# Attention and a binarised FFN: two programs with a barrier become one program per engine

**Profile.** How to read it: one execution, slowest core, us unless ns; L and a number is a source line. 1 busy time by engine, 2 the same in 40 slices (tenths; PEclk the granted TensorE clock), 3 DMA queues, 4 the chain that set the end, 5 groups by cost and what they waited for, 6 DMA issues and landing times.

```text
span 2720.1 us, 92190 instructions
## 1 busy us (share of the span) xinstructions
PE 2686.5 (99%) x38720; PEld 1566.2 (58%) x38720; DVE 2332.4 (86%) x2751; ACT 2260.7 (83%) x2726; POOL 505.0 (19%) x533
## 2 busy tenths in 40 slices
PE   9999999999999999999999999999999999989998
PEld 8888888744444444444444444444444444447887
DVE  7444444389999999999999999999999999979998
ACT  5333333399999999999999999999999999975665
POOL 1000000011111111111111111111111111115665
PEclk9999999999999999999999999999999999999999
DMA  6555555568686777868677686777868677655553
GB/s 231 191 194 192 186 186 186 197 145 167 132 173 137 167 154 153 171 126 175 137 161 166 139 172 133 168 153 154 172 127 175 137 165 159 141 137 187 190 188 136
DMA packets 244281, 446.23 MB, mean 164 GB/s; under 512 B 18626, under 2 KB 133314, under 8 KB 241732
## 3 DMA queue, kind: packets, MB, share of 16 engines
q0 software_dynamic: 55008, 200.30, 39.4%
q1 hardware_dynamic: 179108, 222.61, 25.6%
q10 hardware_dynamic: 9792, 17.83, 1.7%
HBM read 122.43 MB, written 117.96 MB: 88 GB/s over the span
## 4 chain that ended last, share of the span: by engine, by line
PE 78%; issue 1%; DVE 0%; ACT 0%; DMA 0%; POOL 0%; SPq 0%; ACTq 0%; POOLq 0%; DVEq 0%
PE banks L637 34%; PE banks L669 33%; PE banks L1021 6%; PE banks L690 2%; PE banks L1010 1%; PE banks L1003 1%; PE banks L1017 1%; PE banks L1004 0%; ACT y L1039 0%; DVE partial L835 0%; DMA den_in<-scratch_den 0%; DVE stats L1084 0%; DVE clipped L1108 0%; ACT L1035 0%; POOL res L985 0%
## 5 line engine op out<-in xcount | busy, mean ns | idle before, releaser
L780 ACT ACTIVATE probs<-banks 128x1024 f32<-128x1024 f32 x2048 | 1877.7, 1815 | 4.8 <-PE banks L637 4.8
L637 PE MATMUL banks<-score_rows 97*32 97x512 f16 x16384 | 1257.7, 382 | 3.9 <-POOL den_in L595 3.9
L669 PE MATMUL banks<-probs,v_keys 128*32 128x256 f32 x16384 | 1248.8, 379 | 0.5 <-ACT probs L780 0.5
L835 DVE TENSOR_TENSOR partial<-partial,probs 128x1024 f32<-128x1024 f32 x896 | 1038.7, 1220 | 0.0
L669 PEld LDWEIGHTS banks<-probs,v_keys 128*32 128x32 f32 x16384 | 504.9, 110 | 411.5 <-ACT probs L780 0.9
L637 PEld LDWEIGHTS banks<-score_rows 97*32 97x32 f16 x16384 | 342.7, 95 | 520.0 <-ACT probs L780 430.8
L609 POOL DMA_DIRECT2D total<-partial x382 | 328.8, 862 | 1546.6 <-DVE partial L835 1490.2
L831 DVE TENSOR_TENSOR partial<-probs 128x1024 f32<-128x1024 f32 x384 | 453.4, 1221 | 11.3 <-ACT probs L780 2.6
L356 DVE TENSOR_TENSOR qk_lo<-banks,qk_hi 128x512 f16<-128x512 f32 x128 | 88.4, 690 | 241.5 <-ACT qk_hi L311 241.5
L311 ACT ACTIVATE qk_hi<-banks 128x512 f16<-128x512 f32 x128 | 76.0, 595 | 185.1 <-PE banks L228 185.1
L228 PE MATMUL banks<-xT_hi,w_hi 128*128 128x512 f32 x512 | 197.5, 390 | 0.0
(11 more groups left out here) (95 smaller groups left out, 2078.6 us busy)
## 6 DMA issues: line engine op xcount, KB each, us to landing
total<-partial POOLq DMA_DIRECT2D x382, 512.0 KB, 6.4
scratch_q_raw<-qk_raw SPq DMA_DIRECT2D x16, 1024.0 KB, 5.7
scratch_k_raw<-qk_raw SPq DMA_DIRECT2D x16, 1024.0 KB, 5.7
scratch_v<-v_out SPq DMA_DIRECT2D x16, 1024.0 KB, 5.2
score_rows<-scratch_q_hi SPq DMA_DIRECT2D x128, 128.0 KB, 3.3
score_rows<-scratch_k_hi SPq DMA_DIRECT2D x128, 128.0 KB, 3.7
v_keys<-scratch_v SPq DMA_DIRECT2D x64, 256.0 KB, 5.3
scratch_attn<-wf_scaled SPq DMA_DIRECT2D x64, 256.0 KB
```

Of the source, the lines that this page charges most:

```text
L637: last = nc.tensor.matmul(scores_of(phase, unit)[part, i, :], k_rows[:, h, keys], q_rows[:, h, qb * BLK:(qb + 1) * BLK], start=True, stop= ...
L669: last = nc.tensor.matmul(banks[rows, out_bank(qb), cols], v_keys[:, kt, rows], probs[:, kt % P_RING, h, cols], start=(kt == 0 and part == ...
L780: nc.scalar.activation(probs[:, kt % P_RING, heads, :], scores_of(it % SLOTS, qb * UNITS + u), ACT.Exp, scale=SCALE / GAIN ** 2).then_inc( ...
L835: nc.vector.tensor_tensor(into, into, probs[:, kt % P_RING, heads], ALU.add).then_inc(a_sum[pair], 1)
```

**Old kernel.**

| | before |
|---|---|
| median of 3 runs | 2722.1 us (2721.2 to 2722.92) |
| the profiled execution's own time | 2722.26 us |
| its span | 2720.1 us |
| PE busy | 2686.5 us (99%) |
| DVE busy | 2332.4 us (86%) |
| ACT busy | 2260.7 us (83%) |
| POOL busy | 505.0 us (19%) |
| chain: PE L637 / PE L669 / PE L1021 | 34% / 33% / 6% |

**Reference program.**

```python
x = L0_attn_x                                   # (4, 2048, 512) float32
q, k, v = (heads(x @ W.T) for W in (Wq, Wk, Wv))   # 16 heads of 32
attn = softmax(q @ k.T / sqrt(32)) @ v
x = layernorm(x + attn)
w = (weights >= 0) * 2.0 - 1.0                  # (512, 512)
f = clip((x @ w.T) * scale + bias, -100.0, 100.0)
x = layernorm(x + f)
```

**Modification.**

`normalise_and_ffn` no longer has a block: it returns its parts as functions, and the block of `attend` calls them. Its buffers lie over attention's (five slots of the `probs` ring, the rows of q and k, `v_out`), guarded by `wait_for_buffers`; the banks of its PSUM tiles change. The first block is loaded after the stores of the last item's second block, the second block among the last stores. Step 0 stands on TensorE ahead of the last tile's values and on VectorE ahead of its additions; steps 1 and 2 stand ahead of the last denominators and of their copy. The last denominators go to bank 3, and TensorE waits for their copy before step 3. ScalarE runs one square root on a constant after its last exponential.

```diff
@@ attend, SP
-        def finish_stores():
+        def last_stores():
             for h in range(2):
-                sp.wait_ge(a_store[h], (LAST * QB // 2) * 32 + 32)
-            attn_first, den_first, first_in = first
-            sp.dma_start(attn_first[:], dram["attn"][0, :, 0:BLK].rearrange("(c p) t -> p c t", p=P)).then_inc(first_in, 16)
-            sp.wait_ge(a_const, 5)
-            sp.dma_start(den_first[0:H, :], dram["den"][0:H, 0:BLK]).then_inc(first_in, 16)
+                sp.wait_ge(a_store[h], (LAST * QB // 2) * 32 + 32 + 32)
+            last_stage.load_first(sp)
+            store(LAST, QB - 2)
+            last_stage.load_second(sp)
+            store(LAST, QB - 1)
...
         for h in range(2):
             sp.wait_ge(a_store[h], ITEMS * QB // 2 * 32 + 32)
+        last_stage.load_rest(sp)
@@ attend, GpSimd
+        last_stage.wait_for_buffers(pool)
+        last_stage.rest(pool, last_stage.pool_step, 0)
@@ attend, TensorE
-                    last = nc.tensor.matmul(banks[rows, out_bank(qb), cols], ones[:], part[:, h, cols],
+                    last = nc.tensor.matmul(banks[rows, 3 if split else out_bank(qb), cols], ones[:], part[:, h, cols],
...
+                    if it is LAST and qb == QB - 1 and kt == KT - 1 and half == 0:
+                        pe.wait_ge(a_prob, ITEMS * ITEM_UNITS - 2 + SLOTS)
+                        pe.wait_ge(a_dout, ITEMS * QB - 1 + 2)
+                        last_stage.pe_step(0, 0)
                     values(it, qb, kt, half)
...
             else:
+                pe.wait_ge(a_out, ITEMS * QB)
+                last_stage.pe_step(0, 1)
+                last_stage.pe_step(0, 2)
                 for piece in range(len(DEN_TILES)):
                     denominators(it, QB - 1, piece)
+                pe.wait_ge(a_dout, ITEMS * QB + 2)
...
+        last_stage.rest(pe, last_stage.pe_step, 3)
@@ attend, ScalarE
         for it in range(ITEMS):
             item(it)
+        last_stage.act_table(act)
+        last_stage.wait_for_buffers(act)
+        last_stage.rest(act, last_stage.act_step, 0)
+        last_stage.wait_for_outputs(act)
@@ attend, VectorE
+                    if st == ITEMS * QB - 1 and kt == KT - 1:
+                        last_stage.wait_for_buffers(dve)
+                        last_stage.dve_step(0, 0)
...
         copy_out(ITEMS * QB - 1, 1)
+        last_stage.dve_step(0, 1)
+        last_stage.dve_step(0, 2)
         copy_den(ITEMS * QB - 1, 1)
+        last_stage.rest(dve, last_stage.dve_step, 3)
@@ normalise_and_ffn
+    LAST_BLOCK = ITEMS * QB - 1
+    FREE_TILES = KT - 2
+    def slot(i):
+        return shared.probs[:, i]
+    rows32 = early.rows16[:].bitcast(FP32).rearrange("p s h t -> p (s h t)").rearrange("p (k d) -> p k d", d=D)
+    ident3 = shared.ident
...
+    x_in = [early.v_out[:], slot(0)]
+    attnT = [sb("attnT0", [P, DC, BLK], FP32)[:], slot(1)]
+    attn, res1 = slot(2)[:, 0:2], slot(2)[:, 2:4]
+    clipped, res2 = slot(3)[:, 0:2], slot(3)[:, 2:4]
+    y2 = slot(4)
+    yT_hi, yT_lo = early.yT_hi, early.yT_lo
+    y = rows32[:, Y_SLOTS:2 * Y_SLOTS]
...
     def aT_bank(s):
-        return banks[:, s % 2, :]
+        return banks[:, 4 + s % 2, :]
...
     def ffn_bank(s):
-        return banks[:, 4 + s % 2, :]
+        return banks[:, s % 2, :]
...
-    block = ctx.enter_context(nc.Block())
+    def wait_for_buffers(engine):
+        engine.wait_ge(shared.a_pv, LAST_BLOCK * KT + FREE_TILES + P_RING)
+        for pair in range(2):
+            engine.wait_ge(shared.a_sum[pair], LAST_BLOCK * KT + FREE_TILES + P_RING)
...
+    def load_first(sp):
+        sp.wait_ge(f_const, 3)
+        load_rows(sp, 0, 0, 0, 0)
+
+    def load_second(sp):
+        wait_for_buffers(sp)
+        load_rows(sp, 1, 0, BLK, 1)
...
+    def act_table(act):
+        act.wait_ge(f_const, 1)
+        nc.scalar.activation(root[:], eps[:], ACT.Sqrt)
```

More of the change, by code:

```diff
@@ L15 @@
 from concourse import mybir
+from collections import namedtuple
 from contextlib import ExitStack
@@ L404, in _, with attend @@
                                     ALU.mult, ALU.add).then_inc(early.s_qrow, 1)
-def attend(nc, ctx, dram, banks, ffn, first, early):
+def attend(nc, ctx, dram, banks, ffn, shared, early, last_stage):
     wf_scaled = ffn[4]
@@ L471, in scores_of, with den_bank @@
         return banks[:, 2 * slot:2 * slot + 2, :]
+    def den_bank(st):
+        return 3 if st == ITEMS * QB - 1 else out_bank(st % QB)
     def out_bank(qb):
@@ L580, in _ @@
                 store(it, QB - 1)
-            for qb in range(QB):
+            for qb in range(QB - 2):
                 store(LAST, qb)
-            finish_stores()
+            last_stores()
         for h in range(2):
             sp.wait_ge(a_store[h], ITEMS * QB // 2 * 32 + 32)
+        last_stage.load_rest(sp)
     @block.gpsimd
@@ L594, in _ @@
         pool.wait_ge(a_const, 1)
-        nc.gpsimd.memset(first[1][:], 0.0).then_inc(a_const, 4)
+        last_stage.pool_constants(pool)
         pool.sem_inc(m_max, 2)
@@ L620, in _ @@
         pe.sem_inc(a_pv, P_RING)
+        last_stage.pe_credits(pe)
         pe.sem_inc(a_den, 2 * len(DEN_TILES))
@@ L764, in _ @@
         act.sem_inc(a_dout, 2)
+        last_stage.act_credits(act)
         def item(it):
@@ L813, in copy_den @@
             dve.wait_ge(a_store[parity], (st - parity) * 16 + 32)
-            nc.vector.tensor_copy(den_sb[:, parity, :], banks[:, out_bank(parity), :]).then_inc(a_dout, 1)
+            nc.vector.tensor_copy(den_sb[:, parity, :], banks[:, den_bank(st), :]).then_inc(a_dout, 1)
         def item(it, first):
@@ L843, in _, with normalise_and_ffn @@
         copy_out(ITEMS * QB - 1, 1)
+        last_stage.dve_step(0, 1)
+        last_stage.dve_step(0, 2)
         copy_den(ITEMS * QB - 1, 1)
-def normalise_and_ffn(nc, ctx, dram, x, ffn, first, banks, out):
+        last_stage.rest(dve, last_stage.dve_step, 3)
+Stage = namedtuple("Stage", "load_first load_second load_rest pool_constants wait_for_buffers rest pool_step pe_credits pe_step "
+                            "act_credits act_table act_step wait_for_outputs dve_credits dve_step")
+def normalise_and_ffn(nc, ctx, dram, x, ffn, shared, early, banks, out):
     wf_hi, wf_lo, bias_ones, bias_rows, _ = ffn
@@ L860, in normalise_and_ffn @@
     Y_SLOTS = 8
-    ident3 = sb("ident3", [P, P], FP32)
+    LAST_BLOCK = ITEMS * QB - 1
[4 more added lines that the diff above has]
+    ident3 = shared.ident
     eps = sb("eps", [P, 1], FP32)
-    x_in = sb("x_res", [P, 2, TPB, D], FP32)
-    attnT = [first[0], sb("attnT1", [P, DC, BLK], FP32)]
-    den_in = [first[1], sb("den_in1", [P, BLK], FP32)]
+    root = sb("root", [P, 1], FP32)
+    x_in = [early.v_out[:], slot(0)]
+    attnT = [sb("attnT0", [P, DC, BLK], FP32)[:], slot(1)]
+    den_in = [sb(f"den_in{k}", [P, BLK], FP32) for k in range(2)]
     rden = sb("rden", [P, 2, H], FP32)
[L867 to L874, removed]
+    attn, res1 = slot(2)[:, 0:2], slot(2)[:, 2:4]
[3 more added lines that the diff above has]
+    y = rows32[:, Y_SLOTS:2 * Y_SLOTS]
     stats = sb("stats", [P, 2, 2, 6], FP32)
@@ L882, in normalise_and_ffn @@
     f_const = sem("f_const")
-    f_den = sem("f_den")
-    f_in = [first[2], sem("f_in1")]
+    f_in = [sem(f"f_in{k}") for k in range(2)]
     f_x = [sem(f"f_x{k}") for k in range(2)]
@@ L924, in tile, with rest @@
         return r * PERIOD + (j - lag), (j - lag) % PERIOD
-    def all_steps(engine, step):
-        for j in range(PERIOD):
+    def rest(engine, step, start):
+        for j in range(start, PERIOD):
             step(0, j)
@@ new lines, in normalise_and_ffn, with load_x, load_rows @@
+    sp, pool, pe, act, dve = nc.sync, nc.gpsimd, nc.tensor, nc.scalar, nc.vector
+    def load_x(sp, b, k):
+        sp.dma_start(x_in[k], x[bass.ds(b, 1)].rearrange("o p t d -> p (o t) d")).then_inc(f_x[k], 16)
+    def load_rows(sp, b, batch, column, k):
+        src = dram["attn"][bass.ds(batch, 1), :, bass.ds(column, BLK)]
+        sp.dma_start(attnT[k], src.rearrange("o (c p) t -> p (o c) t", p=P)).then_inc(f_in[k], 16)
+        src = dram["den"].rearrange("(n h) t -> n h t", n=N)[bass.ds(batch, 1), :, bass.ds(column, BLK)]
+        sp.dma_start(den_in[k][0:H, :], src.rearrange("o h t -> (o h) t")).then_inc(f_in[k], 16)
+        load_x(sp, b, k)
@@ L954, in _, with load_rest @@
+    def load_first(sp):
[4 more added lines that the diff above has]
+        load_rows(sp, 1, 0, BLK, 1)
+    def load_rest(sp):
         with sp.Fori(0, ROUNDS - 1) as r:
-            blocks = [sp.snap(r * 2 + 1 + i) for i in range(2)]
-            batches = [sp.snap((r * 2 + 1 + i) // QB) for i in range(2)]
-            columns = [sp.snap((r * 2 + 1 + i) % QB * BLK) for i in range(2)]
+            blocks = [sp.snap(r * 2 + 2 + i) for i in range(2)]
+            batches = [sp.snap((r * 2 + 2 + i) // QB) for i in range(2)]
+            columns = [sp.snap((r * 2 + 2 + i) % QB * BLK) for i in range(2)]
@@ L958, in _, with pool_constants @@
```

(189 more changed lines are left out.)

85 lines of the change are left out of this document (4 added, 81 removed).

**After the run.** About level: a run takes 0.28% less time than it did.

| | before | after |
|---|---|---|
| median, 12 runs each, on the same chips | 2722.77 us | 2715.58 us (2714.49 to 2716.19) |
| ratio, 95% interval | | 0.9972 (0.9964 to 0.998) |
| span of the profiled execution | 2720.1 us | 2713.9 us |
| PE busy | 2686.5 us | 2686.4 us |
| first FFN product, begins and ends | 2458.52, 2461.32 | 2452.09, 2455.24 |

A forecast was written before the change was run, and what follows sets the result against it. TensorE was taken to bound both attention and FFN, so only the seam shrinks: the first FFN product starts near 2447 rather than 2458, 11 us earlier, with the 64 steps as before, giving 2711.5 us, range 2707 to 2717.

The forecast's parts named there:

- Only the seam matters: Between attention and FFN: TensorE sets the end on both sides, neither stage gets shorter, and the change acts between them.
- The order of waits up to the last denominators: Seam: additions end near 2432.7, output copy 2433.4, y 2436.5; then transposes 1.1, denominators 3.6, copy 0.7, to 2442.
- the landing of x: Seam of the kernel before: x's arrival takes 6.3 us of the chain; after the change loads land before attention ends.
- What comes behind the copy: TensorE after the denominators' copy: steps 3 and 4 take about 5 us, first FFN product starts near 2447, not 2458.
- the two rounds of transposes: Steps 3 and 4, with attn and y, before the first FFN product: about 5 us, against 5.7 before.
- The low clock: First FFN product: if it meets TensorE's clock still low (granted 0.50 in the seam), about 1 us is lost.
- The way to the other side: FFN on VectorE, thin margin: a step longer by 0.25 us costs 16 us over 64 steps, 2728 us; slower 0.03.

**Why the prediction was right in its direction and 4 us too hopeful.**

**The main cause of the measured 7.2 us** (2722.77 to 2715.58 us) is that the FFN's first product begins 6.4 us earlier, at 2452.09 instead of 2458.52 us. Two parts of the change make it. With the first block's loads alone moved ahead of attention's end, and the barrier kept, the kernel took 2719.85 us, 2.8 us less. With all of the change but the interleaving of steps 0 to 2 it took 2719.95 us, so the interleaving brings the other 4.4 us. Joining the programs brought nothing by itself, because the gap between the stages ended with a jump of TensorE, and the single program kept it. In the kernel before, this jump ran from 2434.67 to 2439.33 us; TensorE was the last engine at the barrier (2439.39, SP 2438.82), and the barrier itself took only 0.31 us from there. With everything joined, nothing interleaved and the jump moved behind TensorE's last step, the kernel took 2715.42 us, 4.4 us less than with the early loads and the barrier.

**Only the seam matters: right.** The prediction held that TensorE bounds attention and FFN, and that the change acts between them only. PE's busy time stayed at 2686.4 us (2686.5 before), and from the end of the first product to the end of the profiled span both kernels take 258.7 to 258.8 us.

**The order of waits up to the last denominators: right, 1.5 us short.** The prediction had VectorE's two last additions end near 2432.7, y (the first normalised tile) near 2436.5 and the denominators' copy at 2442; it ended at 2443.49. One microsecond of the delay is the additions, which ended at 2433.84: 3.42 us for two instead of 2.35, because GpSimd's first residual ran beside them. With this residual held back until the output copy they took 2.35 us, with the load of the second block still running at 386 GB/s, and the output copy began at 2432.40 instead of 2433.76; but the residual then came later, and the denominators' copy ended only 0.41 us earlier. The other half microsecond lies between the output copy and y.

**A reading of the kernel before: too simple.** The prediction put 6.3 us of the chain down to the landing of x. That is how long GpSimd stood idle before its first residual; the residual's other operand was ready only at 2445.62, 1.3 us before it began (2446.94), so the rest of the wait was the jump, the load of `attnT` and the first transposes. The gain of the early loads alone, 2.8 us, is accordingly smaller.

**What comes behind the copy: wrong.** The prediction let TensorE's step 3 of the FFN follow the copy at once and put the first product near 2447. Step 3 came 3.43 us after the copy. TensorE's program for the rest of the FFN stands behind the end of an `If`/`Else`; the kernel runs the first branch and has to jump past the code of the second, and the trace has this branch instruction with 3.34 us in exactly that pause. With these steps put inside the branch, the kernel took 2710.89 us, 4.7 us less. With the jump kept but taken beside the last values, while TensorE idles for 5.3 us in any case, it took 2711.21 us. This pause is the term that the sum left out. Of the 5.1 us by which the first product began late (2452.09 instead of 2447), it is 3.4, the part up to the copy 1.5, and the two rounds of transposes, 5.17 us against about 5, the rest. It turns 11.9 us of gain (2722.77 to 2710.89) into 7.2.

**The low clock: forecast as a risk of 1 us, and tied to the pause.** The granted clock had risen from 0.50 to 1.00 (1.2 to 2.4 GHz) by the denominators' copy; in the pause it fell back, and it stood at 0.50 when step 3 began. Four transposes then took 1.12 us, and 0.66 us without the pause, where the clock stayed at 1.00. The first product took 3.15 us instead of 2.80. So 3.43 us of standing still cost 4.7 us in time.

**The way to the other side did not happen.** A longer FFN step from moved buffers and banks was held possible, for 2728 us. After the first product the steps take 4.01 us in both kernels (begin of the second to begin of the third product: 2462.54 to 2466.55 before, 2456.45 to 2460.46 after).

The range of 2707 to 2717 us held the time; the middle, 2711.5, was that of a kernel without the pause (2710.89 us). That this kernel's first product began at 2447.34, next to the forecast 2447, is in part luck: the denominators' copy ended 1.3 us late (2443.34), and the two rounds behind it took 3.95 us at the high clock instead of about 5.

**What to carry to other kernels.**

When stages are joined into one program, see where each engine's code continues. What stands behind an `If`/`Else` is reached by a jump past the branch not taken, and on the critical path this left TensorE standing for 3.4 to 4.3 us here. Put the code inside the branch, or take the jump while the engine waits anyway. A gap at a barrier need not be the barrier's: look for the engine that arrives last and for what it does just before. Loads that need no engine are the first thing to move across a seam, and can be moved without giving up the barrier. Time in which TensorE stands idle can cost more than its own length, because the clock that it had regained can be lost again.

**What the runs showed of the hardware.**

- A pause of TensorE that no wait explains ("issue" on the chain) can be a jump: 3.43 us with one instruction transfer of 0.02 MB in it, 4.34 us with two. Both the pause and the transfer moved with the jump. The chain, the waits and the timeline leave branches out; the trace's records of the line of the `If` hold one, with 3.34 to 4.66 us in these kernels.
- TensorE's jump back in the loop over the FFN's tiles, in contrast, took 0.08 to 0.26 us.
- A VectorE addition of two fp32 operands of 128x1024 in SBUF takes 1.22 us alone and took 2.285 us beside a GpSimd addition that reads SBUF, which itself went from 1.26 to 1.99 us; the order of their ends looks like turns. DMA traffic of 386 GB/s beside it changed neither.
- Between the last copy of one block and the first instruction of the next 2.84 and 2.87 us passed; from the arrival of the last engine, TensorE behind its jump, it was 0.31 us in both.
- The granted clock of TensorE rose to 1.00 in 2442 to 2443 us and was back at 0.50 after a pause of 3.43 us; without the pause it stayed at 1.00.
- The first FFN product of 12 matmuls took 2.80 us at a granted clock of 1.00. It took 3.15, 3.80 and 4.50 us where the clock was still at 0.50 when it began. With GpSimd's residual held back the clock rose at 2450 us, just before the product, and this took 2.80 us in spite of the pause.
